# One block for the light and the heavy feed-forward of a graph-attention layer

## The edit

Both blocks become one, and the barrier between them is gone, as is the one ahead of the feed-forward. Threshold search, selection, one-hot search, gather and transposes are placed at fixed counts of light products: 23 products instead of 3 in the three pauses where the routing takes its logarithm, 9 between two counts of the search, one comparison at every half product. The low halves of the light hidden values and of the up weights move from GpSimd to VectorE, those of the down weights from VectorE to GpSimd, and the scaled copies that GpSimd read are dropped. The reciprocal roots of the gathered rows, a power on GpSimd before, become three Newton steps on VectorE for all four row tiles at once. The up weights are loaded and split in quarters of columns; the down weights are loaded into the slots of the result rows, once these are stored. Many buffers now share their memory.

```diff
         with nc.If(overflow > 0):
             attend_all(nc, keep, x, adj, rtok, ytab, qtab, qcopy, nattab, x1tab, y2ttab, sem)
-        sem.done()
         feed_forward(nc, keep, y2ttab, x1tab, nattab, w1h, w2h, b2h, out, sem)
...
-PER_STEP = 3
-PER_ROUND = 8
+PER_STEP, PER_GAP = 3, 23
...
-FIRST_ROUND = PER_STEP * ROUTE_STEPS + PER_ROUND
+PRODUCTS = FIRST_LAYER + BACK * NT
+GAPS_AT = [first for first, _ in SEGMENTS[1:]]
+TOTAL_AT = [PER_STEP * (n + 1) + (PER_GAP - PER_STEP) * sum(n >= f for f in GAPS_AT) for n in range(ROUTE_STEPS)]
+PER_ROUND = 9
+FIRST_ROUND = TOTAL_AT[-1] + 28
+ROUND_AT = [FIRST_ROUND + PER_ROUND * r for r in range(ROUNDS)]
+PREFIX_AT = ROUND_AT[-1] + 9
+FIRST_HOT = PREFIX_AT + 11
+HOT_AT = [FIRST_HOT + t // 2 for t in range(NT)]
+FOUND_AT = HOT_AT[-1] + 1
+TURN_AT = [FOUND_AT + 30 + 5 * b for b in range(ROUTED // P)]
...
+        raw_down = [res[:, u].rearrange("p s n -> p (s n)") for u in range(SLOTS)]
+        hot = g32[:, 0:2].bitcast(F16).rearrange("p a c (h t) -> p (a c h) t", t=ROUTED)
+        base = g32[:, 2:4].rearrange("p a c t -> p (a c) t")
+        y_rt = w2h_sb[:, 0].rearrange("p e c n -> p (e c n)").bitcast(F32).rearrange("p (b n) -> p b n", b=B)
...
+                def load_down(u):
+                    sp.wait_ge(res_out[u], 16 * GROUP * (NG // SLOTS))
+                    sp.dma_start(res[:, u], w2h_quarters[u]).then_inc(down_in[u], 16)
...
+            def _(pool):
+                def low_down(u):
+                    pool.wait_ge(down_high, 2 * (u + 1))
+                    pool.tensor_tensor(down_half(u, 1), raw_down[u], down_half(u, 0), ALU.subtract).then_inc(down_low, 1)
...
+                for k in range(tiles_by(FOUND_AT)):
+                    store_rows(k)
+                for b in range(B):
+                    gather_routed(b)
+                for k in range(tiles_by(FOUND_AT), NT):
+                    store_rows(k)
+                for r in range(SLOTS):
+                    pool.wait_ge(res_out[r], 16 * GROUP * (NG // SLOTS))
+                for b in range(B):
+                    gather_base(b)
+                for u in range(KC):
+                    low_down(u)
...
+            def _(dve):
+                def low_hidden(g, c):
+                    dve.wait_ge(halves_ready, g + 1)
+                    dve.scalar_tensor_tensor(g_hl[:, g, 1, c], g32[:, g % RINGS, c], YS, g_hl[:, g, 0, c], ALU.mult, ALU.subtract
+                                             ).then_inc(low_ready, 1)
+                def low_up(u, k):
+                    dve.wait_ge(up_high, KC * u + k + 1)
+                    dve.scalar_tensor_tensor(up_half(u, k, 1), raw_up[:, u, k], keep["gain_h"][:, k:k + 1], up_half(u, k, 0),
+                                             ALU.mult, ALU.subtract).then_inc(up_low, 1)
...
+                def results(begin, end):
+                    for k in range(tiles_by(begin), tiles_by(end)):
+                        result(k)
...
+                for r in range(ROUNDS):
+                    find.step(dve.tensor_tensor(cand[:, :], steps[:, :], threshold[:, :].broadcast_to([P, WAYS]), ALU.bitwise_or))
...
+                    dve.tensor_reduce(count[:, :], reached[:, :, :], AX_X, ALU.add).then_inc(counted, 1)
+                    dve.tensor_single_scalar(steps[:, :], steps[:, :], 3, ALU.logical_shift_right)
+                    if r < HIDDEN:
+                        low_hidden(7, r)
+                    elif r - HIDDEN < KC:
+                        low_up(0, r - HIDDEN)
+                    results(shown, ROUND_AT[r])
+                    shown = ROUND_AT[r]
+                    dve.wait_ge(totalled, r + 1)
...
+                for t in range(NT):
+                    wait(dve, hot_used, t - HOT + 1)
+                    dve.tensor_scalar(hot[:, t % HOT], slots[:, :], place[:, t:t + 1], None, ALU.is_equal).then_inc(hot_ready, 1)
+                    results(shown, HOT_AT[t] - 3)
+                    shown = HOT_AT[t] - 3
...
+                results(FOUND_AT, TURN_AT[0] - 16)
+                for b in range(B):
+                    routed_statistics(b)
+                routed_roots()
...
                 for c in range(HC):
+                    if c < HC - KC:
+                        low_up(c // KC + 1, c % KC)
                     dve.wait_ge(u_act, c + 1)
...
             def _(act):
+                def split_down(u):
+                    act.wait_ge(down_in[u], 16)
+                    act.activation(raw_down[u], raw_down[u], ACT.Copy, scale=YS).then_inc(down_high, 1)
+                    act.wait_ge(down_high, 2 * u + 1)
+                    act.activation(down_half(u, 0), raw_down[u], ACT.Copy).then_inc(down_high, 1)
...
                 for c in range(HC):
                     act.wait_ge(u_full, c + 1)
...
+                    if 4 <= c < 4 + 2 * KC and c % 2 == 0:
+                        split_down(c // 2 - 2)
...
             def _(pe):
+                def between(products):
+                    for n in range(ROUTE_STEPS):
+                        if products == TOTAL_AT[n]:
+                            total(n)
+                    for r in range(ROUNDS):
+                        if products == ROUND_AT[r]:
+                            count_total(r)
+                    if products == PREFIX_AT:
+                        prefix()
+                    if products == FIRST_HOT:
+                        clear_found()
+                    for t in range(NT):
+                        if products == HOT_AT[t]:
+                            find_rows(t)
+                    if products == FOUND_AT:
+                        close_found()
+                    for b in range(B):
+                        if products == TURN_AT[b]:
+                            turn_rows(b)
...
                 pe.wait_ge(r_low, B)
                 for c in range(HC):
-                    if c >= 4:
-                        pe.wait_ge(u_act, c - 3)
+                    if c % 4 == 0:
+                        pe.wait_ge(up_low, KC * (c // 4 + 1))
+                    wait(pe, u_act, c - 3)
...
                 pe.wait_ge(u_act, HC)
+                pe.wait_ge(down_low, KC)
```

More of the change, by code:

```diff
@@ L1448 @@
 SLOTS = 4
-def round_at(r):
-    return FIRST_ROUND + PER_ROUND * r
+RINGS = 4
+QUARTER = HH // KC
 def tiles_by(products):
@@ new lines, in feed_forward @@
+        eighths = sb("eighths", [P, P], F32)
+        logits = sb("logits", [P, NT + 1], F32)
+        args, weights = sb("args", [P, NT + 1], F32), sb("weights", [P, NT + 1], F32)
+        part, centre, s_top, s_part = (sb(n, [P, 1], F32) for n in ("part_sum", "centre", "s_top", "s_part"))
+        s_one = sb("s_one", [1, 1], F32)
+        junk, log_a, low = sb("junk", [P, NT], F32), sb("log_a", [P, 1], F32), sb("low", [P, NT], F32)
+        steps_i, steps = sb("steps_i", [P, WAYS], I32), sb("steps", [P, WAYS], I32)
@@ new lines, in feed_forward @@
+        slots_i, p_i, t_i = w2h_sb[:, 1, 0, 0].bitcast(mybir.dt.int16), sb("p_i", [P, 1], I32), sb("t_i", [P, NT], I32)
+        pos_i, pos_part = sb("pos_i", [P, NT], I32), sb("pos_part", [P, 2, NT], I32)
+        cand = sb("cand", [P, WAYS], I32)
+        reached = w2h_sb[:, 1, 0, 1].bitcast(F32).rearrange("p (w t) -> p w t", w=WAYS)
+        count = sb("count", [P, WAYS], F32)
+        met = sb("met", [P, WAYS], F32)
+        chosen, in_row = sb("chosen", [P, 2, NT], F32), sb("in_row", [P, 2], F32)
@@ new lines, in feed_forward @@
+        run, order, held = sb("run_r", [P, 2, NT + 1], F32), sb("order", [P, 2, NT], F32), sb("held", [P, 2, NT], F32)
+        first_of, place, gain = sb("first_of", [P, 2], F32), sb("place", [P, NT], F32), sb("gain", [P, NT], F32)
+        found = sb("found", [P, B, FACTS], F32)
+        spot_f, spot = sb("spot_f", [P, B], F32), sb("spot_i", [P, B], I32)
+        token_f, token, gains = sb("token_f", [P, B], F32), sb("token", [P, B], I32), sb("gains_r", [P, B], F32)
+        stats_r, mv_r = sb("stats_r", [P, B, 6], F32), sb("mv_r", [P, B, 2], F32)
@@ new lines, in feed_forward @@
+        ps_n = pb("ps_n", [P, 2 * P], F32)
+        ps_row, ps_top, ps_count = ps_n[0:1, 0:P], ps_n[:, P:P + 1], ps_n[:, 0:WAYS]
+        ps_f = ps_n[:, 2 * WAYS:2 * WAYS + B * FACTS].rearrange("p (b n) -> p b n", b=B)
+        g_in = [sem(f"g_in{h}") for h in range(2)]
+        x1_in = [sem(f"x1_in{r}") for r in range(SLOTS)]
+        res_out = [sem(f"res_out{r}") for r in range(SLOTS)]
+        up_in, down_in = [sem(f"up_in{u}") for u in range(KC)], [sem(f"down_in{u}") for u in range(KC)]
+        rows_in = [sem(f"rows_in{b}") for b in range(B)]
@@ new lines, in _ @@
+                dve.tensor_reduce(s_part[:, :], keep["s"], AX_X, ALU.max).then_inc(top_in, 1)
+                dve.tensor_copy(logits[:, 0:NT], keep["s"])
+                ch.step(dve.memset(logits[:, NT:NT + 1], 0.0))
+                dve.wait_ge(top_row, 1)
+                dve.tensor_reduce(s_one[:, :], ps_row, AX_X, ALU.max).then_inc(top_one, 1)
+                dve.wait_ge(top_out, 1)
```

(144 more changed lines are left out.)

607 lines of the change are left out of this document (199 added, 408 removed).

## The computation

```python
def coor_descent_route(x, routing_token, num_tokens):      # num_tokens = 512
    s = einsum('bnd,d->bn', x, routing_token)
    constant = EPS * log(K_ROUTE)
    a, b = 0, -relu(s)
    for _ in range(50):
        a = constant - EPS * logsumexp((s + b) / EPS)
        b = -relu(s + a)
    scores = exp((s + a + b) / EPS)
    sel_scores, sel_idx = top_k(scores, num_tokens)
    return sel_scores + stop_gradient(1.0 - sel_scores), sel_idx

def ffn(x, gamma, w1, b1, w2, b2):
    h = rms_norm(x, gamma)
    return gelu(h @ w1 + b1) @ w2 + b2

light_out = ffn(x, gamma_light, w1_light, b1_light, w2_light, b2_light)       # 512 -> 256 -> 512
sel_scores, sel_idx = coor_descent_route(x, routing_token, 512)
routed_out = ffn(x[sel_idx], gamma_heavy, w1_heavy, b1_heavy, w2_heavy, b2_heavy)   # 512 -> 2048 -> 512
heavy_out = zeros_like(x).at[sel_idx].set(routed_out * sel_scores)
x = x + light_out + heavy_out           # x of the layer norm on the right, as computed before
```

## Where the time went without the edit

| what | value |
|---|---|
| median of 3 runs | 940.81 us |
| profiled execution, its own time | 946.12 us |
| its span in the profile | 944.3 us |
| TensorE busy, matmul | 689.8 us (73%) |
| VectorE busy | 576.4 us (61%) |
| ScalarE busy | 471.0 us (50%) |
| GpSimd busy | 473.7 us (50%) |
| mean granted TensorE clock | 0.856 of full speed |
| 720 to 740 us: TensorE, VectorE, ScalarE, GpSimd busy | 10.80, 11.58, 9.33, 6.13 us |
| 780 to 800 us: the same | 13.76, 8.88, 3.82, 8.53 us |
| 820 to 840 us: the same | 10.09, 14.90, 0.00, 5.39 us |
| 860 to 880 us: the same | 20.00, 8.73, 5.03, 0.00 us |

### One profiled run, no edit

One profiled execution on the slowest core, in us unless ns is written; L12 is line 12 of the kernel. 1 busy time (PEld: TensorE's weight loads), 2 busy tenths in 40 slices (PEclk: granted clock), 3 DMA queues, 4 the chain that ended last, 5 costly groups with the idle time before them and its releaser, 6 DMA issues. The chain is left out here.

```text
span 944.3 us, 10504 instructions
## 1 busy us (share of the span) xinstructions
PE 689.8 (73%) x3209; PEld 332.2 (35%) x3209; DVE 576.4 (61%) x1655; ACT 471.0 (50%) x703; POOL 473.7 (50%) x439
## 2 busy tenths in 40 slices
PE   5655568486810779799888999962856797649997
PEld 2323234243400333344434444431533342334343
DVE  4997747878955365688668877541234774463311
ACT  3866878696921244466556676751676501012200
POOL 2344385587447777777666757410243364340000
PEclk9777879798965879799999999985887788759999
DMA  9999989999846555889877872124742568320000
GB/s 348 398 413 388 360 313 397 379 389 401 302 160 210 176 182 177 287 291 217 285 247 226 295 242 96 68 89 137 287 159 90 169 214 303 116 86 4 1 13 32
DMA packets 81285, 211.22 MB, mean 224 GB/s; under 512 B 13124, under 2 KB 14148, under 8 KB 80712
## 3 DMA queue, kind: packets, MB, share of 16 engines
q1 hardware_dynamic: 58248, 139.60, 39.7%
q0 software_dynamic: 22976, 70.90, 24.0%
HBM read 166.85 MB, written 43.61 MB: 223 GB/s over the span
## 5 line engine op out<-in xcount | busy, mean ns | idle before, releaser
L865 POOL DMA_INDIRECT y_src<-qytab,idx x160 | 165.5, 1034 | 55.0 <-issue 46.0
L453 DVE FIND_INDEX8 raw<-ones,adj_sb 128x8 uint32<-128x1032 f32 x128 | 154.5, 1225 | 0.0
L904 PE MATMUL u_bank<-y_src,diag 128*128 128x512 f32 x320 | 146.3, 605 | 3.9 <-ACT diag L966 3.9
L1059 DVE CUSTOM_DVE_ANT_0 dot_junk<-own_src,y_src,rk 128x512 f32<-128x512 f32 x160 | 110.3, 749 | 53.5 <-DMA y_src<-qytab,idx 51.5
L565 ACT ACTIVATE counted_junk<-adj_sb 128x4096 f16<-128x4096 uint32 x32 | 115.9, 3622 | 14.6 <-DMA adj_sb<-in_adj 14.6
L922 PE MATMUL o_bank<-wv,mix_t 128*128 128x512 f16 x384 | 99.9, 416 | 28.2 <-DVE mix_t L1091 28.2
L688 PE MATMUL ps_q<-m_hl,y_t 128*128 128x512 f16 x384 | 105.3, 414 | 12.5 <-ACT q L582 6.6
L387 POOL TENSOR_SCALAR y<-xg,mv,rstd 128x512 f32<-128x512 f32 x32 | 66.6, 2080 | 34.5 <-DMA qytab<-y 33.8
L904 PEld LDWEIGHTS u_bank<-y_src,diag 128*128 128x128 f32 x320 | 59.4, 194 | 67.9 <-issue 67.4
L668 PE MATMUL ps_t<-ident,y_rows 128*128 128x128 f16 x256 | 23.5, 246 | 64.8 <-POOL y_rows L392 64.8
L922 PEld LDWEIGHTS o_bank<-wv,mix_t 128*128 128x128 f16 x384 | 37.5, 105 | 81.8 <-DVE mix_t L1091 31.1
(11 more groups left out here) (337 smaller groups left out, 1309.5 us busy)
## 6 DMA issues: line engine op xcount, KB each, us to landing
adj_sb<-in_adj SPq DMA_DIRECT2D x32, 2048.0 KB, 12.2
xg<-in_x SPq DMA_DIRECT2D x8, 1024.0 KB, 14.0
qytab<-y SPq DMA_DIRECT2D x32, 256.0 KB, 11.5
qytab<-q SPq DMA_DIRECT2D x32, 256.0 KB, 11.2
x1tab<-x SPq DMA_DIRECT2D x32, 256.0 KB, 4.3
y2ttab<-y_t SPq DMA_DIRECT2D x32, 256.0 KB, 3.6
res<-y2ttab SPq DMA_DIRECT2D x8, 1024.0 KB, 5.7
heavy_raw<-in_L_ffn_w_heavy SPq DMA_DIRECT2D x8, 1024.0 KB, 9.4
```

The source lines that it names most:

```text
L453: last = dve.max_index(raw[:, t // GROUP % 2, t % GROUP, r * FIRST:(r + 1) * FIRST], ones8[:, :], adj_sb[:, t % ADJ, r, :])
L865: pool.indirect_dma_start(out=y_src[:, c % RING, :], out_offset=None, in_=qy_rows, in_offset=bass.IndirectOffsetOnAxis(ap=idx[:, u, n:n + ...
L904: pe.matmul(u_bank[b][:, :], diag[:, (CHUNK0[u] + n) % DIAGS, :], y_src[:, (CHUNK0[u] + n) % RING, :], start=(n == 0), stop=False, skip_gr ...
L1059: dve.tensor_tensor_reduce(out=dot_junk[:, c % JUNK], in0=own_src[:, u % QR, 0], in1=y_src[:, c % RING], scale=1.0, scalar=rk[:, TILES[u], ...
```

## Measured

Run time went down by 4.4%.

The kernel after takes 902.27 us (median of 4 runs, 898.97 to 903.86), the kernel before beside it 942.64 us (939.82 to 944.49): ratio 0.9556, 95% interval 0.9527 to 0.9585, 40.4 us less. The forecast was 907 us. The spans of the two profiled executions are 944.3 and 902.1 us.

The account below looks back on a forecast made before the run. The prediction took VectorE as the bound of the woven part. Heavy products start some 37 us earlier, 3 us are given back in the heavy phase: 940.8 - 34 = 907 us, between 896 and 923.

Parts of the forecast that it names:

- The first product: Start of the light products behind attention; the prediction gave no time for it and named no saving there.
- The fifty routing sums would end near 727 us: Routing: last sum near 727 instead of 722 us, with 20 products (about 4.6 us) going into each of three pauses.
- The first count of the threshold search 8 us behind the last sum: Start of the threshold search: first count about 8 us after the last routing sum, at 735 us.
- Search rounds of 3.4 us: Search counts: 3.4 us each, against 3.3 us apart before, with GpSimd no longer working beside them, to 767 us.
- VectorE is the bound of the woven part: Light products woven with routing, search and gather: VectorE becomes the limit, so times were reckoned by it.
- From the last count on: selection 5, comparisons 12 to 13, facts to norms 15, transposes and last results 11 us: Chain between search and heavy products: these lengths, reaching 785 us after the comparisons, 800 after norms, 811 at the end.
- The heavy products at 811 us: Start of the first heavy phase: at 811 instead of 848.3 us, some 37 us earlier.
- 3 us are given back in the first heavy phase: First heavy phase: 3 us lost to new low halves on VectorE and GpSimd and down weights on ScalarE.
- The way to 943 us: the down weights come too late: Down weights, loaded near 815 us: if their chain ended 35 us or more after the first heavy phase, 943 us; slower: 0.04.

## Review

### Why the prediction came out right, and where steps of it did not

**The cause of the gain.** The change wins 40.4 us (942.64 to 902.27 us, ratio 0.9556), and most of it comes from making light products in pauses of TensorE: with 23 products in each of the routing's three pauses and 28 before the search, and all else as before, the old kernel falls by 26.2 us (943.05 to 916.86 us). In the traces some 15 us of that lie behind the search, where 80 products fewer were left, and 10.4 us within it, where VectorE steps no longer met long GpSimd operations and no half-clock products followed a wait; no run parts these last two. With 7 products instead of 23 in each of the three pauses of the new kernel (the others made ahead of the search), the time rises from 902.27 to 913.69 us. An empty pause costs in two ways: TensorE waited 3.3, 5.3 and 5.9 us in the three, and the 5.5, 5.0 and 3.6 us behind them then went at a granted clock of 0.50 (1.2 GHz), so that a step of three products took 1.5 us and not 0.8.

**The rest of the gain.** Selection, row search and gather put back behind the light products cost 11 us (913.34 us; 7 us in the trace from the first light product to the first heavy one). The barrier ahead of the feed-forward put back costs 3.6 us by the times and 4.1 us by the trace. In the traces alone, with no run that takes them out, stand the barrier between the two old blocks (from the last light result's end at 814.7 us to the first step of the selection at 819.4, 4.6 us) and a TensorE wait of 5.9 us in the middle of the light results, in which VectorE stood for a quarter of the down weights; the new kernel loads these later. Against them stand the 12 us given back in the first heavy phase (902.27 to 890.12 us, see below). They make 26 + 11 + 4 + 5 + 6 - 12 = 40 us, near the measured 40.4. That is partly chance: the 11 us may be 7, such parts need not add up, and the 5 and the 6 are read, not tested.

**Step by step.** *The first product.* I left out what the removed barrier saves: from attention's end to the first product 10.4 us, 15.2 before. Missed by 5 us.

*The fifty routing sums would end near 727 us.* They ended at 709.1. 7 us of this are the earlier start. I put the three old pauses at 3 to 4 us each (they were 3.3, 5.3 and 5.9), so that the new products seemed to add 5 us to the stretch, and I did not take away the half-clock steps that the old pauses caused, some 7 us by the lengths above: from first product to last sum 57.7 us, where I had reckoned some 69. This step failed, in the direction of too little gain.

*The first count of the threshold search 8 us behind the last sum.* 8.9 us; right.

*Search rounds of 3.4 us.* They took 2.64 us (23.8 us for nine). I had taken 3.3 us from the old spacing, which held VectorE steps of 2.1 and 4.3 us that lay under GpSimd operations. I wrote that GpSimd would no longer work beside them, and did not subtract them.

*VectorE is the bound of the woven part.* The runs do not bear this out. With the low halves of the light hidden values made by GpSimd again, VectorE had some 11 us less to do, and the time stayed the same (900.39 us). From the first light product to the first heavy one VectorE was busy for 85.8 of 135.4 us and TensorE for 115.9, so that neither was full; what share of the rest is hand-overs between the two stays open.

*From the last count on: selection 5, comparisons 12 to 13, facts to norms 15, transposes and last results 11 us.* Measured 6.0, 11.3, 14.6 and 13.1 us: 45 us against 44 forecast. That the chain keeps its length within the weave was right too; the price of it is that TensorE waits 9.1 us for a light result that VectorE makes after the norms, which I had not named.

*The heavy products at 811 us.* They began at 786.8, for the reasons above (2 us of it are attention, which ended earlier in this profile).

*3 us are given back in the first heavy phase.* This is the term that was mis-sized most: it gave back 18.8 us (65.2 us for 46.4). I had named all three engines' new work there, and in the way to the other side even that GpSimd would hold VectorE up, but put no time on it. What VectorE met was exclusion: a VectorE operation that met one of GpSimd's ended only when that did. Four GpSimd operations of 4.1 to 4.5 us, the low halves of the down weights, each held a VectorE operation of 0.43 us for 3.8 to 4.3 us, in two pairs close behind each other, and the low halves of the next up weights stood behind them in VectorE's order; TensorE waited 16.3 us for these in two waits, and behind the first wait the granted clock was 0.50 (1.2 GHz). With the same four operations on VectorE, 2.28 us each, the phase takes 49.8 us and the kernel 890.12 us, which is faster than the change itself.

*The way to 943 us: the down weights come too late.* They did not set the end: no wait of TensorE in the second heavy phase names them, and its first product started 2.4 us behind the last of the first phase, as before.

So the 907 us were near 902.27 us partly by luck: two errors, 24 us too little gained ahead of the heavy products and 16 us too little lost in them, stood against each other, and 8 us too little gain was left of them.

**What the move to GpSimd costs.** The same operation of 2048 elements took 4.08 us on GpSimd, 4.49 us where a VectorE operation was under way at its start, and 2.28 us on VectorE. The Trainium skill (GPSIMD Engine Reference, section 3.1) has 4497 and 2293 ns for an addition of 2048 float32 values; the traces are 9% below the first and agree with the second. Each of the four, made by GpSimd, cost VectorE 3.4 to 3.9 us in a blocked step, and so more than the 2.28 us that it took off it.

### What to carry to other kernels

Where a serial chain on small operations pauses a TensorE stream, look first for how many products fit into each pause, and count the slow steps behind the pause as part of its price. When work moves to GpSimd to relieve VectorE, look what VectorE does at that moment, in two-port or two-input operations, and what stands behind that in its queue; busy shares do not show it. And before taking a spacing from the old trace, strip it of the long steps that the change itself removes.

### What the runs showed of the hardware that was not expected

Whether a GpSimd operation hurts depends on which VectorE operation meets it: eight of 2.13 us put back beside the routing, which also took some 11 us off VectorE, left the time the same (900.39 us), and the accumulating form beside them kept its 0.25 us, while four of 4.1 to 4.5 us beside a plain float32-to-float16 scaling cost 12 us. A barrier with the clearing of semaphores cost 4.1 to 4.8 us: with it no engine worked for 8.8 us and not 4.5, and the first load of rows was issued 4.3 us later. And the part of the kernel that no one touched ended between 639.4 and 645.3 us in the eight profiles, so differences of a few microseconds are better read from the first light product on than from the span's start.
